# Position attention's tables, scales, split weights and first rows made inside the expert stage ahead of it

## The edit

A new function `position_ahead` allocates the tables, scales, parts and stacks of position attention ahead of the first expert stage, and gives each engine a piece of the start section to do in a certain group G of that stage. The stacks share their memory with the expert weights in float32, which are no longer read once they are split. The first expert stage is written out, without the loop. The scaling of the bias table, one VectorE instruction before, becomes 17 of ScalarE. Attention's start section goes. In attention itself, the normalization of a group's outputs (`NORM`) moves ahead of the splitting of the maxima on VectorE, and the use `oT0` of the shared bank moves from slot 7 to slot 8.

```diff
+def position_ahead(nc, C, ctx):
...
+    C.stack_mem = sb("stacks", [P, 2, H // HG, 2, S], F16)
...
+    def sync_ahead(sp, weights_split):
+        sp.dma_start(last_row.rearrange("p (a h) -> p a h", h=H), ...).then_inc(last_in, 16)
+        sp.wait_ge(weights_split, 5)
+        for e in range(2):
+            at = HALF * e
+            sp.dma_start(stacks[0][at + R_CLIP:at + R_CLIP + 2, :, :, :], C.clipped[e]).then_inc(rows_in, 16)
+            sp.dma_start(stacks[1][at + R_MAX:at + R_MAX + 2, :, :, :], C.minus_unit).then_inc(rows_in, 16)
+        sp.wait_ge(last_step, 2)
...
+        write(sp, 0, 0, 0)
+        write(sp, 0, 0, 1)
+        read(sp, 0, 0)
+        read(sp, 0, 1)
+
+    def pool_ahead(pool, G):
...
+        if G == 3:
+            pool.wait_ge(tops_ready, 8)
+            pool.partition_all_reduce(top_all[:, :], top[:, :], P, RMAX).then_inc(tops_all, 1)
+        if G == 10:
...
+            pool.tensor_tensor(rstd[:, :], var_eps[:, :], mhalf[:, :], ALU.pow).then_inc(rstd_ready, 1)
+        if G in (13, 14):
+            k = G - 13
+            pool.wait_ge(x_taken, k + 1)
...
+        if G == 15:
+            for side in range(2):
+                pool.wait_ge(first_taken, side + 1)
+                pool.tensor_tensor(parts[:, side, 0, :], proj[:, side, :], zero[:, 0:1].broadcast_to([P, S]),
+                                   ALU.add).then_inc(split_step, 1)
...
+    def scalar_ahead(act, G, late, banks):
...
+        if G in (5, 6) and late == 0:
+            for w, hi, lo, at in W_PARTS[2 * (G - 5):2 * (G - 5) + 2]:
+                act.activation(hi, w, ACT.Copy, scale=split_scale[:, at:at + 1]).then_inc(w_hi_ready, 1)
+        if G == 6 and late == 0:
...
+                act.activation(table[:, lo:hi], bank[:, 0:hi - lo], ACT.Copy, scale=b_scale[:, 0:1]).then_inc(table_hi, 1)
+        if 6 <= G <= 14:
+            n = 2 * (G - 6) + late
+            if n < C.TAB_CHUNKS:
+                chunk = bias_tab[:, n * S:(n + 1) * S]
+                act.activation(chunk, chunk, ACT.Copy, scale=s_scale[:, 0:1]).then_inc(tab_ready, 1)
+        if G == 12 and late == 0:
...
+                act.activation(turned32[:, k, :], banks[k][:, :], ACT.Copy).then_inc(x_taken, 1)
+        if G == 15 and late == 0:
+            act.wait_ge(first_projected, 1)
...
+    def vector_ahead(dve, G, banks):
...
+        if G == 1:
...
+        if G == 2:
...
+        if G == 4:
...
+        if G == 5:
...
+        if G == 6:
...
+            split_weights(0)
+        if G == 7:
+            split_weights(1)
+            split_weights(2)
+        if G == 8:
+            split_weights(3)
...
+        if G == 9:
...
+        if G == 11:
...
+    def tensor_ahead(pe, G, banks):
+        if G == 6:
...
+        if G == 12:
...
+        if G == 15:
+            pe.wait_ge(rows_split, 4)
+            pe.wait_ge(w_lo_ready, 4)
...
+    def banks_free(pe, G):
+        if G == 7:
+            pe.wait_ge(table_lo, 4)
+        if G == 13:
+            pe.wait_ge(x_taken, 2)
 def position_attention(nc, C):
-        USES = {"qk2": (0, 2), "qk3": (4, 6), "oT0": (7,), "v0": (10, 12), ...
+        USES = {"qk2": (0, 2), "qk3": (4, 6), "oT0": (8,), "v0": (10, 12), ...
...
+                    if of_group(kind, t, NORM):
+                        g = group_of(t, NORM)
...
                     if of_group(kind, t, GROUP):
                         g = group_of(t, GROUP)
...
-                    if of_group(kind, t, NORM):
-                        g = group_of(t, NORM)
...
-                dve.wait_ge(tab_ready, 1)
+                dve.wait_ge(C.tab_ready, C.TAB_CHUNKS)
                 all_batches(dve, slot)
...
 def token_ffn(...):
         def pipelined(eng, group):
-            with eng.Fori(0, NG // 2 - 1) as i:
-                group(i * 2, 0, 2)
-                group(i * 2 + 1, 1, 2)
+            if ahead is not None:
+                for G in range(NG - 2):
+                    group(G, G % 2, 2)
+            else:
+                with eng.Fori(0, NG // 2 - 1) as i:
...
                     for j in range(TG):
                         if j == 2 and left == 2:
                             rstd_of(G + 2)
+                        if j == 2 and ahead is not None:
+                            ahead.pool(pool, G)
                         sum_parts(G, j)
...
+                    if ahead is not None:
+                        ahead.scalar(act, G, 0, xT_ps)
                     gated_parts(G, par, 2)
                     gated_parts(G, par, 3)
+                    if ahead is not None:
+                        ahead.scalar(act, G, 1, xT_ps)
...
                     if left == 2:
                         layernorm(G + 2)
                     finish(G, 3)
+                    if ahead is not None:
+                        ahead.vector(dve, G, xT_ps)
...
                     experts(G, par, 0)
+                    if ahead is not None:
+                        ahead.banks_free(pe, G)
                     if left:
                         turn(G + 1)
                     experts(G, par, 1)
                     if left:
                         gate_logits(G + 1, 1 - par)
+                    if ahead is not None:
+                        ahead.tensor(pe, G, xT_ps)
                     experts(G, par, 2)
                     experts(G, par, 3)
```

More of the change, by code:

```diff
@@ L953, in position_attention @@
[L953 to L971, removed]
+        bias_tab, b_cols, b_v, b_o = C.bias_tab, C.b_cols, C.b_v, C.b_o
+        stacks, table, eye2, s_unscale = C.stacks, C.table, C.eye2, C.s_unscale
+        qk_take, v_take, out_take = C.qk_take, C.v_take, C.out_take
+        stats, mv, var_eps, rstd, mhalf, zero = C.stats, C.mv, C.var_eps, C.rstd, C.mhalf, C.zero
@@ L972, in position_attention @@
+        xn, proj, turned32, parts = C.xn, C.proj, C.turned32, C.parts
+        w_in_hi, w_in_lo, w_out_hi, w_out_lo = C.w_in_hi, C.w_in_lo, C.w_out_hi, C.w_out_lo
+        probsT = sb("probsT", [P, QT, HG, S])
+        xT_hi = (C.xT_hi0, sb("xT_hi1", [P, KD, S], F16))
+        xT_lo = (C.xT_lo0, sb("xT_lo1", [P, KD, S], F16))
         v_sb = sb("v_sb", [P, QT, H * (HD + 1) + HD])
@@ L977, in position_attention @@
         recip = sb("recip", [P, QT, HG])
-        parts = sb("parts", [P, 2, 2, S], F16)
         o_sb = sb("o_sb", [P, S])
         o_tok = sb("o_tok", [P, QT, D])
-        turned32 = sb("turned32", [P, KD, S])
         oT_hi = sb("oT_hi", [P, KD, S], F16)
         oT_lo = sb("oT_lo", [P, KD, S], F16)
[L984 to L1008, removed]
+        stats_ready, mv_ready, var_ready, rstd_ready, xn_ready = (C.stats_ready, C.mv_ready, C.var_ready, C.rstd_ready,
+                                                                  C.xn_ready)
+        split_step, written, stack_in, rows_split = C.split_step, C.written, C.stack_in, C.rows_split
+        v_const = sem("v_const")
         max_in = [sem(f"max_in{n}") for n in range(H // HG)]
@@ L1030, in position_attention @@
         MAX_READ = 16 * 2
[L1031 to L1036, removed]
+        USES = {"qk2": (0, 2), "qk3": (4, 6), "oT0": (8,), "v0": (10, 12), "xT0": (13,), "v1": (14, 16), "xT1": (17,),
                 "qk0": (18, 20), "oT1": (21,), "qk1": (22, 24), "out0": (26, 28), "out1": (30, 31)}
@@ L1042, in position_attention @@
         names = {
-            "start": list(OF_NEXT_BATCH),
             "first": [u for u in USES if u not in OF_LAST_BATCH],
@@ L1052, in uses_before @@
             ahead, behind = len(OF_NEXT_BATCH), len(OF_LAST_BATCH)
-            base = {"start": 0, "first": ahead, "mid": b * len(USES) + (ahead - behind),
-                    "last": b * len(USES) + (ahead - behind), "end": b * len(USES) - behind}[kind]
+            base = {"first": 0, "mid": b * len(USES) - behind, "last": b * len(USES) - behind,
+                    "end": b * len(USES) - behind - ahead}[kind]
             return base + names[kind].index(use)
         def turns_before(b, kind, use):
-            base = {"start": 0, "first": 2, "mid": 4 * b, "last": 4 * b, "end": 4 * b - 2}[kind]
+            base = {"first": 2, "mid": 4 * b, "last": 4 * b, "end": 4 * b - 2}[kind]
             return base + [u for u in TURNS if u in names[kind]].index(use)
@@ L1084, in batch_of @@
         def batch_of(b, kind, i):
-            return b if kind == "start" or i >= 2 else b + 1
+            return b if i >= 2 else b + 1
         def lags(kind, t, delay):
@@ L1106, in _ @@
             def _(sp):
[L1107 to L1121, removed]
                 def read_max(b, g):
@@ L1146, in batch @@
                             sp.wait_ge(stack_in[g], READ * b)
-                    write(b, 1, 0)
+                    C.write_parts(sp, b, 1, 0)
                     read_max(b, 0)
-                    write(b, 1, 1)
+                    C.write_parts(sp, b, 1, 1)
                     for g in range(2, 4):
@@ L1152, in batch @@
                             scored(b - 1, g)
-                        read(b, g)
+                        C.read_stack(sp, b, g)
```

(131 more changed lines are left out.)

320 lines of the change are left out of this document (239 added, 81 removed).

## The program it belongs to

```python
def ffn(x):                                   # 8 experts, 2 kept, D = O = 256
    logits = einsum('bsd,ed->bse', x, gate_w) + gate_b
    logits = where(in_top_2(logits), logits, -inf)
    expert_out = einsum('bsd,edo->bseo', x, expert_w) + expert_b
    return einsum('bseo,bse->bso', expert_out, softmax(logits))

def position_attention(x):                    # 16 heads of 16
    diff = clip(pos[None, :] - pos[:, None] + 1023, 0, 1023)
    bias = rel_emb[diff].reshape(h, s, s)     # added for every sequence
    q, k, v = heads(split(x @ W_in + b_in, 3))
    attn = softmax(einsum('bhqd,bhkd->bhqk', q, k) / sqrt(16) + bias)
    return merge(einsum('bhqk,bhkd->bhqd', attn, v)) @ W_out + b_out

x = x + ffn(layernorm(x))
x = x + position_attention(layernorm(x))
x = x + ffn(layernorm(x))
```

## Baseline

| what | value |
|---|---|
| time, median of 3 | 2390.89 us (2390.13 to 2392.83) |
| time of the profiled execution | 2389.6 us |
| its span in the profile | 2387.8 us |
| TensorE busy | 2115.9 us (89%) |
| VectorE busy | 1828.7 us (77%) |
| ScalarE busy | 1281.0 us (54%) |
| GpSimd busy | 785.8 us (33%) |
| granted clock of TensorE over 880 to 900 us | 0.67 |
| TensorE busy over 1000 to 1100 us, in attention | 94.60 us |

### One profiled run, no edit

One profiled execution on the slowest core, in us unless ns is written; L12 is line 12 of the kernel. 1 busy time (PEld: TensorE's weight loads), 2 busy tenths in 40 slices (PEclk: granted clock), 3 DMA queues, 4 the chain that ended last, 5 costly groups with the idle time before them and its releaser, 6 DMA issues. The chain is left out here.

```text
span 2387.8 us, 50588 instructions
## 1 busy us (share of the span) xinstructions
PE 2115.9 (89%) x15981; PEld 988.4 (41%) x15981; DVE 1828.7 (77%) x5653; ACT 1281.0 (54%) x2639; POOL 785.8 (33%) x830
## 2 busy tenths in 40 slices
PE   5699899759999983999999999999999965999998
PEld 4588457624444430233333333333333322444443
DVE  6699345478888865788888888888888836888886
ACT  6655245323333321677777777777777752333332
POOL 3444112113443433233333333333332211343443
PEclk7799999979999995899999999999999996999999
DMA  7000000120000000111111111111111100000000
GB/s 219 1 0 0 1 1 2 38 103 0 0 0 0 0 2 27 47 47 47 42 47 47 46 43 44 46 41 44 46 47 42 47 23 16 27 18 26 18 26 27
DMA packets 87275, 77.41 MB, mean 32 GB/s; under 512 B 32574, under 2 KB 77470, under 8 KB 86446
## 3 DMA queue, kind: packets, MB, share of 16 engines
q1 hardware_dynamic: 87094, 75.13, 10.8%
HBM read 49.34 MB, written 25.73 MB: 31 GB/s over the span
## 5 line engine op out<-in xcount | busy, mean ns | idle before, releaser
L1412 DVE CUSTOM_DVE_ANT_0 b_biased<-b_s_ps,b_bias_tab 128x512 bf16<-128x512 f32 x1024 | 665.5, 687 | 166.8 <-PE b_s_ps L1554 146.1
L1295 ACT ACTIVATE b_probsT<-b_t_ps,b_s_unscale 128x512 f32<-128x512 f32 x1024 | 648.0, 686 | 221.0 <-PE b_t_ps L1574 216.2
L1860 ACT ACTIVATE part_f<-experts__f,gscaled_f 128x256 f32<-128x256 f32 x512 | 215.0, 471 | 426.6 <-PE experts__f L2111 426.6
L2111 PE MATMUL experts__f<-w_hi_f,xT_hi_f 128*128 128x512 f16 x1024 | 391.8, 383 | 0.0
L2111 PE MATMUL experts__f<-w_lo_f,xT_hi_f 128*128 128x512 f16 x1024 | 390.5, 381 | 0.0
L2111 PE MATMUL experts__f<-w_hi_f,xT_lo_f 128*128 128x512 f16 x1024 | 390.2, 381 | 0.0
L1815 POOL TENSOR_TENSOR pair_f<-part_f 128x512 f32<-128x512 f32 x128 | 166.5, 1301 | 439.2 <-ACT part_f L1860 439.2
L1591 PE MATMUL b_o_ps<-b_probsT,b_v_sb 128*32 128x512 f32 x2048 | 275.4, 609 | 30.4 <-DVE b_o_tok L1443 27.1
L1973 DVE SCALAR_TENSOR_TENSOR acc_f<-experts__f,gscaled_f,acc_f 128x256 f32<-128x256 f32 x384 | 185.8, 484 | 73.2 <-PE experts__f L2111 60.5
L1554 PE MATMUL b_s_ps<-b_k_stacks,b_q_stacks 48*128 48x512 f16 x1024 | 204.1, 395 | 31.7 <-DMA b_k_stacks<-b_probsT 19.1
L1567 PE MATMUL b_t_ps<-b_q_stacks,b_k_stacks 52*128 52x512 f16 x1024 | 197.5, 382 | 9.2 <-ACT b_probsT L1295 7.4
(11 more groups left out here) (246 smaller groups left out, 3637.1 us busy)
## 6 DMA issues: line engine op xcount, KB each, us to landing
b_q_stacks<-b_q_parts SPq DMA_DIRECT2D x384, 32.0 KB, 1.8
b_k_stacks<-b_k_parts SPq DMA_DIRECT2D x384, 32.0 KB, 1.8
xres<-in_x_dram SPq DMA_DIRECT2D x16, 512.0 KB, 4.2
b_q_parts<-b_parts SPq DMA_DIRECT2D x32, 256.0 KB, 2.0
b_k_parts<-b_parts SPq DMA_DIRECT2D x32, 256.0 KB, 2.0
out_dram<-xres SPq DMA_DIRECT2D x16, 512.0 KB, 2.9
b_bias_tab<-b_ext SPq DMA_DIRECT2D x1, 4352.0 KB, 12.5
w_f<-in_few_dram SPq DMA_DIRECT2D x2, 2048.0 KB
```

The lines of the kernel that those rows point to most:

```text
L1295: act.activation(probsT[:, kt, 2 * hp + e, :], bank(t_ps, e, t)[:, :], ACT.Exp, scale=s_unscale[:, 0:1]).then_inc(exp_done, 1)
L1412: dve.tensor_tensor_reduce(out=biased[:, t % 2, e, :], in0=bank(s_ps, e, t)[:, :], in1=bias_tab[:, window * S:(window + 1) * S], scale=1.0 ...
L1860: act.activation(part[:, j % 2, e - 4, :], main[n][:, h * D:(h + 1) * D], ACT.Copy, scale=gscaled[:, par, j, e:e + 1]).then_inc(scalar_fre ...
L2111: ins = pe.matmul(main[n][:, :], xs[:, par, j, k, :], ws[:, k, n * 512:(n + 1) * 512], start=(m == 0), stop=(m == 3 * KD - 1))
```

## On the chip

Run time went down by 2.5%.

The changed kernel takes 2331.72 us (median of 4 runs, 2329.1 to 2332.66) where the kernel before took 2391.86 us: a ratio of 0.9746, 95% interval 0.9729 to 0.9762, some 60 us less. The profiled execution took 2332.36 us, with a span of 2330.6 us.

A forecast was written before the change was run, and what follows sets the result against it. The prediction took TensorE to bound the kernel, except in the serial chain between the stages. It summed 2390.9 - 49 - 5 + 4.4 + 10 + 1 - 18 to about 2334 us, 2312 to 2356 for 8 in 10.

The forecast's parts named there:

- The start section's chain lay on the path: Between first expert stage and attention: serial chain of scales, splits, projections and transfers goes, first score follows at once; about 49 us saved.
- a late transfer: Last group of the expert stage: transfers issued late may hold the stage's end for 1 us.
- A clock gain at attention's start: Start of attention: the lower clock, 0.66 over 900 to 1000, goes since TensorE arrives busy; 5 us saved.
- TensorE's own added instructions: First expert stage: 25 added TensorE instructions, at 100 us for 565, cost about 4.4 us.
- Stalls from work put on VectorE: First expert stage: some 20 us more VectorE work in nine lumps makes TensorE wait for banks; 10 us added.
- The normalization ahead of the maxima: Attention, on VectorE: of 27.1 us that TensorE waited for the normalization of outputs, 18 us saved.
- the turn's slot: Attention, on TensorE: moving one turn by a slot counts as nothing.

## Looking back

### Why the time came out as predicted, and which terms did not

The kernel went from 2391.86 to 2331.72 us, and the forecast was 2334. The total was right, but by terms that erred to both sides.

**The main cause.** Two things made the gain, in sizes of about three to two. The larger is not what the change is named for: on VectorE the normalization of outputs was put ahead of the splitting of the maxima, and one turn of outputs on TensorE went a slot later. With both undone and the start section still moved, the kernel took 2367.95 us, so these two small edits are worth 36.2 us. The move of tables, scales, weights and first projections into the expert stage is worth the rest, 2391.09 - 2367.95 = 23.1 us (95% interval 19 to 28; 2391.09 is the kernel before, measured beside it): by the traces of before and after it takes 47.1 us out between the last expert product and the first score and gives 23.7 back as a longer expert stage, 2.1 of them by a clock that came up later in that one execution.

**The start section's chain lay on the path: right.** The forecast took 49 us from it, as the first score was to follow the stage's end by half a microsecond and a late transfer was to hold the end by one more. The gap between the last expert product and the first score fell from 53.8 to 6.6 us. By the trace, the transfers of stacks in the last group were issued until 912.23, 1.9 us behind VectorE's last update, where the forecast had one; the first score came 0.7 us later.

**A clock gain at attention's start, 5 us: wrong.** The step said that TensorE arrives busy and so keeps its clock. It arrived behind a pause of 6.3 us, and the granted clock was 0.50 over attention's first 25 us, as before; it rose 39 us behind the first score (36 before), so nothing was gained.

**TensorE's own added instructions, 4.4 us: right**, read as 2.6 us for twelve products and 0.8 and 1.1 for two sets of transposes.

**Stalls from work put on VectorE, 10 us: right as a mechanism, but the largest stall was missed.** The step set lumps of 2 to 3 us against slack of under 2 us in a group of 22 (a group takes 23.52). Groups behind a piece of VectorE's work grew by 0.4 to 1.7 us, about 7.5 in sum, while groups without added work kept 23.52 us to the hundredth. This part rests on the trace alone. What the forecast passed over is GpSimd's reduction over the partitions: with it replaced by a copy the kernel took 2320.94 us, 10.8 less, and the group around it 23.52 us in place of 33.12. GpSimd does nothing else for 13 us around it, though it shows 0.39 us of work, VectorE waits 7.9 us for a sum, TensorE 4.9 us for VectorE, and the clock falls to 0.68 over 615 to 622 us.

**The normalization ahead of the maxima, 18 us: the mechanism was right, the size was half.** The step counted two thirds of 27.1 us of TensorE's waits, and took the turn's slot as nothing. The waits went altogether (0.3 us left). By the two traces attention became 34.7 us shorter: 26.5 of them are idle time of TensorE, and some 4.5 are three stretches of low clock behind the longest wait, which no list of waits shows. The remaining 4 us are in no wait, and no run shows where they lie. The slot was not nothing: with the start section moved and neither edit the kernel took 2367.95 us, with the later slot alone 2341.52, with the new order alone 2337.35, with both 2331.72. So the slot is worth 26.4 us where it comes first and 5.6 where it comes second, the order 30.6 and 9.8.

**What the longest wait was.** Making GpSimd start its split a little later, with nothing else changed in the kernel before, gave 15.9 us. A VectorE instruction on 128x16 numbers, the first of the splitting of the maxima, which takes 0.17 us elsewhere, took 0.91 while GpSimd's ran, and ended when that one ended, 0.03 us behind it in all fifteen batches; the normalization, and behind it TensorE, waited for it. The Trainium skill, "SBUF — State Buffer", section "Who interferes with whom", states that VectorE in its two-port modes and GpSimd exclude each other for a whole instruction, and that tensor_scalar can enter such a mode; the trace agrees, with 0.91 us against 0.17. With the later slot GpSimd's instruction starts behind it; in the new order with the slot as before, VectorE's starts 0.87 us into GpSimd's instruction, near that one's end, and takes 0.19 us. Either takes the hold away, which is why the two can't be added. Taken one upon the other the 36.2 us read as follows: the collision with GpSimd 15.9; the slot beyond that 10.5, of which 7.1 are waits (TensorE waited 16.0 us for the normalization without the collision, 8.9 with the later slot, where the turn is work for it); the order on top 9.8, about the 8.9 us of waits that were left. The first of these was measured on the kernel before, the others with the start section moved.

The misses, by the two traces: 9 us more than forecast in the expert stage, 1 in the gap and 5 for the clock, against 17 in attention. They nearly cancel, so the closeness of the total is luck and says little for the terms.

### What to carry to other kernels

A prologue moved into a busy stage is not free there: cost each piece on the engine that gets it by what that engine's consumers wait for, and look for instructions like GpSimd's reduction here, whose shown time (0.39 us) was a thirtieth of what it held (13 us). Short waits in the steady state can be worth more than a visible gap: 1.8 us in each of fifteen batches, with what hung on them, were worth 36.2 us, the gap of 50 us only 23.1 once its work had found another place. Two edits against the same wait have to be undone together as well as singly; undone singly they looked worth 15 us, together they were worth 36. And look at the durations of short instructions, not only at waits: the one that GpSimd held shows as 0.91 us of work on VectorE.

### What the runs showed of the hardware

- A wait of TensorE of 1.21 us in a stretch that was otherwise busy was followed, in three of fifteen batches (four of fifteen in the kernel with the start section's move alone), by about 3 us at a granted clock of 0.52; in the kernels whose waits there were 0.6 us or less no batch showed it.
- A VectorE instruction on 128x16 numbers that started while a GpSimd instruction on 128x512 numbers ran ended 0.03 us behind it, whether it had started 0.16 us (0.91 us long) or 0.87 us (0.19 us long) into it.
- In a pause of 6.3 us between two busy stages, from 906.7 to 912.9, the granted clock fell from 1.00 to 0.50 at 911.1. It rose again at 952.0, 39 us behind the first score; over the 14 us before that TensorE was busy for 13.0.
- GpSimd's reduction over the partitions of 128x8 numbers stands with 0.39 us in the trace, but GpSimd ran nothing for 5.9 us before and 6.9 us after it. In the kernel before, in the start section, it ran nothing for 6.0 us before it; behind it two memsets ran at once, and 6.9 us stood ahead of the next tensor_tensor. At the start of each pause stand two instructions that change GpSimd's configuration, one pair on the reduction's line and one on the line of the next tensor_tensor; with the copy in place of the reduction neither they nor the pauses are at that place. The Trainium skill, "GPSIMD Engine Reference", section "Terminology", says that such an instruction brings a library of code into GpSimd's memory at run time; that the 13 us are this loading was not tried by a run. The two pairs in the changed kernel's trace:

```profile
L1046 POOLq MODIFY_POOL_CONFIG  x2: 11/11/11, 599.8 to 599.8; - x2
...
L1943 POOLq MODIFY_POOL_CONFIG  x2: 108/108/108, 605.8 to 605.8; - x2
```
